# Three shares instead of two in the last expert layer, with the later placing between the tile slots

**Profiler page.** How to read it: one execution, slowest core, us unless ns; L and a number is a source line. 1 busy time by engine, 2 the same in 40 slices (tenths; PEclk the granted TensorE clock), 3 DMA queues, 4 the chain that set the end, 5 groups by cost and what they waited for, 6 DMA issues and landing times. The chain is left out here.

```text
span 1111.0 us, 15462 instructions
## 1 busy us (share of the span) xinstructions
PE 768.4 (69%) x3624; PEld 436.1 (39%) x3624; DVE 722.6 (65%) x2047; ACT 560.4 (50%) x1299; POOL 589.1 (53%) x639
## 2 busy tenths in 40 slices
PE   3682888656699999756648888888824349999600
PEld 2321555343466666422213333333313326666400
DVE  5657888694343334679569999999958463333533
ACT  1251211372255455357677777777745245455633
POOL 3102343255771171688228888888854767270174
PEclk9686555656899999977759999999965559999855
DMA  9400000000233252410000000000000024342132
GB/s 343 126 1 0 2 0 0 1 1 33 72 119 91 78 136 73 153 27 19 0 0 1 0 0 0 0 0 0 0 1 1 33 73 129 97 127 84 58 80 81
DMA packets 70894, 56.76 MB, mean 51 GB/s; under 512 B 5680, under 2 KB 66096, under 8 KB 70192
## 3 DMA queue, kind: packets, MB, share of 16 engines
q1 hardware_dynamic: 62352, 35.70, 10.9%
q0 software_dynamic: 8192, 16.79, 4.8%
q10 hardware_dynamic: 288, 3.54, 0.7%
HBM read 29.28 MB, written 26.74 MB: 50 GB/s over the span
## 5 line engine op out<-in xcount | busy, mean ns | idle before, releaser
L1290 POOL DMA_INDIRECT big<-made_rows,row_of x128 | 123.5, 965 | 174.0 <-issue 78.9
L1778 POOL TENSOR_TENSOR scratch<-scratch 128x512 f32<-128x512 f32 x128 | 160.7, 1271 | 71.3 <-ACT scratch L1748 36.1
L1405 DVE TENSOR_TENSOR scratch<-scratch,bank 128x256 f32<-128x256 f32 x160 | 67.2, 421 | 171.2 <-ACT scratch L1387 167.2
L1353 PE MATMUL bank<-experts_up,scratch 128*128 x320 | 167.9, 607 | 2.9 <-ACT scratch L1382 2.9
L1275 POOL DMA_INDIRECT sorted_rows<-big,row_of x128 | 124.6, 974 | 66.5 <-issue 36.9
L1692 DVE TENSOR_TENSOR_SCAN scratch<-bank,scratch 128x512 f32<-128x512 f32 x128 | 153.0, 1211 | 0.0
L1796 PE MATMUL bank<-scratch,pk 128*128 128x512 f32 x256 | 137.6, 621 | 1.2 <-POOL scratch L1778 0.4
L207 POOL TENSOR_TENSOR rstd<-var,pow_c 128x4 f32<-128x4 f32 x72 | 78.6, 1092 | 73.0 <-DVE var L190 39.3
L1741 ACT ACTIVATE bank<-big,scratch 128x512 f32 (+1 forms) x128 | 88.4, 691 | 53.9 <-DVE scratch L1692 53.4
L1387 ACT ACTIVATE scratch<-bank 128x256 f32<-128x256 f32 x160 | 61.3, 383 | 95.7 <-PE bank L1353 95.6
L1369 PE MATMUL bank<-experts_down,scratch 128*128 x640 | 98.6, 277 | 0.1
(11 more groups left out here) (265 smaller groups left out, 1530.8 us busy)
## 6 DMA issues: line engine op xcount, KB each, us to landing
scratch<-sorted_rows SPq DMA_DIRECT2D x40, 256.0 KB
made_rows<-scratch SPq DMA_DIRECT2D x40, 256.0 KB, 2.4
sorted_rows<-zeros SPq DMA_DIRECT2D x1, 3072.0 KB, 29.3
sorted_rows<-zeros SPq DMA_DIRECT2D x1, 2560.0 KB, 21.3
experts_up<-up ACTq DMA_DIRECT2D x1, 2304.0 KB, 10.2
xres<-x SPq DMA_DIRECT2D x4, 512.0 KB, 9.2
sorted_rows<-big,row_of POOLq DMA_INDIRECT x128, 2.2
big<-made_rows,row_of POOLq DMA_INDIRECT x128, 2.6
```

The lines of the kernel that those rows point to most:

```text
L1290: nc.gpsimd.indirect_dma_start(dst[k][:, t, :], None, made_d[n][h][:, :], bass.IndirectOffsetOnAxis(ap=row_of[:, k, t:t + 1], axis=0)).the ...
L1353: nc.tensor.matmul(bank[:, GU + o, :], xT2[:, o, :], experts_up[:, e, :], start=True, stop=True).then_inc(sg("gu_done"), 1)
L1778: nc.gpsimd.tensor_tensor(yc8[:, s % 8], sta[:, s % 4], cs[:, s % 4], ALU.mult).then_inc(sg("yc_ready"), 1)
```

**Old kernel.**

| what | value |
| --- | --- |
| time, median of 3 runs | 1114.7 us (1114.2 to 1117.26) |
| profiled execution, its own time | 1112.87 us |
| span of the profile | 1111.0 us |
| TensorE matmuls busy | 768.4 us (69%) |
| VectorE busy | 722.6 us (65%) |
| GpSimd busy | 589.1 us (53%) |
| ScalarE busy | 560.4 us (50%) |
| mean granted TensorE clock | 0.795 of full speed |
| last expert layer, 907.61 to 1046 us: TensorE busy in 950 to 1000 | 47.47 of 50 us, clock 0.97 |
| after the last slot: GpSimd busy in 1050 to 1075 | 18.91 of 25 us, TensorE 0 |

**Computes.**

```python
def _L1_ffn_ref(x, ln_gamma, ln_beta, router_w, gate_up_w, down_w):
    xn = _layernorm(x, ln_gamma, ln_beta)
    xf = xn.reshape(-1, D)
    logits = jnp.clip(xf @ router_w.T, -CLAMP, CLAMP)
    m = jnp.max(logits, axis=-1, keepdims=True)
    e = jnp.exp(logits - m)
    probs = e / (jnp.sum(e, axis=-1, keepdims=True) + ROUTER_EPS)
    probs = jnp.clip(probs, ROUTER_EPS, 1.0)
    topk_p, topk_i = jax.lax.top_k(probs, TOP_K)        # TOP_K = 2
    dense_gate = jnp.zeros((N, N_EXPERTS)).at[jnp.arange(N)[:, None], topk_i].add(topk_p)
    out = jnp.zeros_like(xf)
    for eid in range(N_EXPERTS):                         # N_EXPERTS = 8, D_FF = 256
        xe = xf * dense_gate[:, eid:eid + 1]
        gate, up = jnp.split(xe @ gate_up_w[eid].T, 2, axis=-1)
        out = out + (jax.nn.silu(gate) * up) @ down_w[eid].T
    return x + out.reshape(B, S, D)

x = x + _layernorm(_L1_ffn_ref(_layernorm(x, axis=-1), ...), axis=-1)
```

**Change tried.** The last expert layer gets three shares of 3, 3 and 2 batches (32 + 32 + 24 = 88 slots). The placing of the first share stays ahead of the slots; of the others only the clipped logits and the exponent stay there, and the rest is written as a Python generator whose steps are issued after the work of a slot: four steps a slot from slot 1 for the second share, three from slot 22 for the third. The rows of the second choice (ScalarE) come two a slot from slots 12 and 37, the rank matmuls after slots 7 and 30. The ranks of the later shares lie in the second of the two banks of the transposed rows, so that the transposes of this layer use one bank. The normalised input, the sums of both gathered results and the moments of the first five batches are issued between the slots from 58 and 61 on, one batch every six slots. A `yield` ends a step; in the functions not shown one was put after each instruction, and after every fourth scan.

```diff
-SHARES = (Shares(4, 4), Shares(3, 5))
+SHARES = (Shares(4, 4), Shares(3, 3, 2))
...
@@ -1118,7 +1118,9 @@
                 h = places_at(1, s, ROUTE_LAG)
                 if h is not None:
                     v.wait_ge(sg("lg_out"), BATCH + b + 1)
-                    place1(v, h)
+                    place1_keys(v, h)
+                    if h == 0:
+                        at_once(place1(v, 0))
...
@@ -1177,46 +1174,59 @@
                     if b >= 2:
                         pe.wait_ge(sg("lg_out"), BATCH + b - 1)
                     logits(pe, 1, b, L0B + b % 2)
-                h = places_at(1, s, ROUTE_LAG)
-                if h is not None:
-                    rank(pe, 1, h)
-            rank(pe, 1, SHARES[1].n - 1)
+                if places_at(1, s, ROUTE_LAG) == 0:
+                    rank(pe, 1, 0)
...
         def ranked(n, tl, k):
 
-            cols = bank[:, RANK_B[n], (k * TILES + tl.start) * EXPERTS:(k * TILES + tl.stop) * EXPERTS]
+            at = XT + 1 if n == 1 and tl.start else RANK_B[n]
+            cols = bank[:, at, (k * TILES + tl.start) * EXPERTS:(k * TILES + tl.stop) * EXPERTS]
             return cols.rearrange("p (t e) -> p t e", e=EXPERTS)
...
+        PLACE_FROM, PLACE_RATE = {1: 1, 2: 22}, {1: 4, 2: 3}
+        SECOND_FROM, RANK_AT = {1: 12, 2: 37}, {1: 7, 2: 30}
+        NORM_FROM, FINAL_FROM, FINAL_EVERY, FINAL_EARLY = 58, 61, 6, 5
+
+        def turned_at(n, m):
+
+            return XT + m % 2 if n == 0 else XT
...
@@ -1345,7 +1380,9 @@
                         pe.wait_ge(sg("experts_ready"), shares_before(n, SHARES[n].at.index(s)) + 1)
                     if m % 4 == 0:
                         pe.wait_ge(sg(f"rows_in{m // 4 % 2}"), dma0 + 16 * (r * (ROUND // 8) + m // 8 + 1))
-                    nc.tensor.transpose(bank[:, XT + m % 2, 0:P], xr[:, m // 4 % 2, m % 4, :], ident).then_inc(sg("x_turned"), 1)
+                    if n == 1:
+                        need(pe, "xT_in", s, at0)
+                    nc.tensor.transpose(bank[:, turned_at(n, m), 0:P], xr[:, m // 4 % 2, m % 4, :], ident).then_inc(sg("x_turned"), 1)
                 if has(n, s, 1):
                     o = (m - 1) % 2
                     e = loaded[s - 1]
@@ -1369,17 +1406,18 @@
                         i = nc.tensor.matmul(bank[:, YB + o, 0:H], hTb[:, o, c * P:(c + 1) * P], experts_down[:, e, c, :],
                                              start=(c == 0), stop=(c == 1))
                     i.then_inc(sg("y_done"), 1)
+                beside(s)
...
+        def place1_keys(v, h):
+            tl, of, wide = share_of(1, h)
+            vdo(v, nc.vector.tensor_scalar(of(lg), of(lg), -10000.0, 10000.0, ALU.max, ALU.min))
+            vdo(v, nc.vector.tensor_reduce(m32[:, 0, tl], of(lg), AX, ALU.max))
+            nc.vector.tensor_tensor(of(key), of(lg), wide(m32[:, 0]), ALU.subtract).then_inc(sg("key_ready"), 1)
+
         def place1(v, h):
             tl, of, wide = share_of(1, h)
             m1 = lambda k: m32[:, k, tl]
-            vdo(v, nc.vector.tensor_scalar(of(lg), of(lg), -10000.0, 10000.0, ALU.max, ALU.min))
-            vdo(v, nc.vector.tensor_reduce(m1(0), of(lg), AX, ALU.max))
-            nc.vector.tensor_tensor(of(key), of(lg), wide(m32[:, 0]), ALU.subtract).then_inc(sg("key_ready"), 1)
             v.wait_ge(sg("pr_ready"), 1 + h + 1)
             vdo(v, nc.vector.tensor_reduce(m1(0), of(pr), AX, ALU.add))
+            yield
             vdo(v, nc.vector.tensor_scalar(m1(0), m1(0), 1e-8, None, ALU.add))
+            yield
             vdo(v, nc.vector.reciprocal(m1(1), m1(0)))
+            yield
             vdo(v, nc.vector.tensor_tensor(of(pr), of(pr), wide(m32[:, 1]), ALU.mult))
+            yield
             vdo(v, nc.vector.tensor_scalar(of(pr), of(pr), 1e-8, 1.0, ALU.max, ALU.min))
+            yield
             vdo(v, nc.vector.tensor_copy(of(key), of(pr)))
-            for step in PLACING:
-                step(v, 1, h)
-                if step is second_choice:
-                    weights(v, 1, h)
+            yield
+            yield from first_choice(v, 1, h)
+            yield from second_choice(v, 1, h)
+            yield from weights(v, 1, h)
+            yield from count_rows(v, 1, h)
+            yield from sorted_places(v, 1, h)
             for b in SHARES[1].batches(h):
                 for t in range(b * TPB, (b + 1) * TPB):
                     i = nc.vector.tensor_scalar(xe[0][:, t, :], rows1[:, t, :], gain[:, 0, t:t + 1], None, ALU.mult)
-                i.then_inc(sg("xe0_ready"), 1)
+                    if t == (b + 1) * TPB - 1:
+                        i.then_inc(sg("xe0_ready"), 1)
+                    yield
+            yield from tile_experts(v, 1, h)
+
+        def final_steps(v, b):
+            four = slice(b * TPB, (b + 1) * TPB)
+            v.wait_ge(sg(f"back{b}"), 2 * 16 * 2 * TPB)
+            v.wait_ge(sg("x_normed"), b + 1)
+            for k in range(2):
+                vdo(v, nc.vector.tensor_tensor(f_res[:, four, :], f_res[:, four, :], xe[k][:, four, :], ALU.add))
+                yield
+            stats(v, f_res, b)
+            yield
+            last_asked[b] = moments(v, b * TPB, (b + 1) * TPB)
+            yield
+
+        def final_slot_vector(v, s):
+
+            b, j = divmod(s - FINAL_FROM, FINAL_EVERY)
+            if 0 <= b < FINAL_EARLY and j < 4:
+                if j == 0:
+                    finals[b] = final_steps(v, b)
+                next(finals[b])
+
+        finals = {}
+
+        def place_slot_vector(v, s):
+
+            for h in range(1, SHARES[1].n):
+                if s >= PLACE_FROM[h]:
+                    if h not in placing:
+                        placing[h] = place1(v, h)
+                    for _ in range(PLACE_RATE[h]):
+                        if next(placing[h], "done") == "done":
+                            break
+            final_slot_vector(v, s)
+
+        placing = {}
 
         last_asked = {}
 
         def moe1_vector(v):
-            experts_vector(v, 1)
+            experts_vector(v, 1, lambda s: place_slot_vector(v, s))
             for s in range(BATCH + 2):
-                if s < BATCH:
-                    four = slice(s * TPB, (s + 1) * TPB)
-                    v.wait_ge(sg(f"back{s}"), 2 * 16 * 2 * TPB)
-                    v.wait_ge(sg("x_normed"), s + 1)
-                    for k in range(2):
-                        vdo(v, nc.vector.tensor_tensor(f_res[:, four, :], f_res[:, four, :], xe[k][:, four, :], ALU.add))
-                    stats(v, f_res, s)
-                    last_asked[s] = moments(v, s * TPB, (s + 1) * TPB)
+                if FINAL_EARLY <= s < BATCH:
+                    at_once(final_steps(v, s))
...
-                    i.then_inc(sg("xe1_ready"), 1)
+                        if t == (b + 1) * TPB - 1:
+                            i.then_inc(sg("xe1_ready"), 1)
+                        yield
 
             flow_scalar(act, "scan", f_res,
                         lambda s, asked: route_slot_scalar(act, s, asked, share, second_rows), ROUTE_LAG)
-            experts_scalar(act, 1)
+            turning = {}
+
+            def place_slot_scalar(s):
+                for h in range(1, SHARES[1].n):
+                    if s >= SECOND_FROM[h]:
+                        if h not in turning:
+                            turning[h] = second_rows(h)
+                        for _ in range(2):
+                            if next(turning[h], "done") == "done":
+                                break
+                if s >= NORM_FROM and (s - NORM_FROM) // FINAL_EVERY < FINAL_EARLY:
+                    b, j = divmod(s - NORM_FROM, FINAL_EVERY)
+                    if j < TPB:
+                        t = b * TPB + j
+                        i = nc.scalar.activation(f_res[:, t, :], xres[:, t, :], ACT.Identity, bias=shift[:, t:t + 1],
+                                                 scale=rstd[:, t:t + 1])
+                        if j == TPB - 1:
+                            i.then_inc(sg("x_normed"), 1)
+
+            experts_scalar(act, 1, place_slot_scalar)
             for s in range(-1, BATCH + 1):
-                if s + 1 < BATCH:
-                    layer_norm(f_res, xres, s + 1).then_inc(sg("x_normed"), 1)
+                if FINAL_EARLY <= s + 1 + FINAL_EARLY < BATCH:
+                    layer_norm(f_res, xres, s + 1 + FINAL_EARLY).then_inc(sg("x_normed"), 1)
...
         def moe1_tensor(pe):
             route_tensor(pe)
-            experts_tensor(pe, 1)
+            experts_tensor(pe, 1, lambda s: [rank(pe, 1, h) for h in range(1, SHARES[1].n) if s == RANK_AT[h]])
```

More of the change, by code:

```diff
@@ L995, in front_vector @@
                     for step in PLACING:
-                        step(v, 0, h)
+                        at_once(step(v, 0, h))
             asked_of["memory"] = (branch, fresh)
@@ L999, in front_vector @@
             for h in range(SHARES[0].n):
-                weights(v, 0, h)
+                at_once(weights(v, 0, h))
         def shared_product(v, b):
```

(32 more changed lines are left out.)

5 lines of the change are left out of this document (removed).

**Predicted.** TensorE was taken to pace the slots at 1.64 us and GpSimd's gathers, 1.25 us apart, to bound what follows. The terms -30 + 13 - 2 + 8 = -11 us gave 1103 us, range 1093 to 1115.

**Outcome.** Faster: a run takes 0.6% less time than it did.

The changed kernel takes 1110.1 us, median of 11 runs (1103.0 to 1112.2), against 1116.7 us for the kernel before beside it (11 runs, 1113.5 to 1118.5). The ratio is 0.994, with a 95% interval of 0.992 to 0.996: faster by 6.6 us. Timed once more, with the last of the experiments, it took 1108.3 us (12 runs), ratio 0.993 (0.990 to 0.996).

A forecast was written before the change was run, and what follows sets the result against it.

The forecast's parts named there:

- a sum of gains and losses of -11 us: Over the last expert layer: -30 for gathers, +13 for slots, -2 at the start, +8 for work between slots.
- the smaller last share: Behind the last slot: 20 tiles become 8, so 24 of 40 gathers at 1.25 us move under the slots, -30 us.
- The eight more slots of a third share: In the last layer's slots: a third share adds eight slots at 1.64 us each, +13 us.
- the wait for rows between shares: Between shares: second share's scatters start later but are 24 instead of 40, so the wait stays about as it was.
- The allowance of 8 us for work between the slots: Inside the slots: 2 us placing overrun, 3 us rank matmuls and their wait, 3 us ScalarE's extra rows and early sums.
- The start: Ahead of the first slot: the first share's last scatter still limits it, so the first big matmul comes perhaps 2 us sooner.
- The strongest way to a slower kernel: In the slots: in-order VectorE waits for a late gather or rank, stopping all engines; 20 us more, 1123 us; slower 0.13.

**Why the forecast had the direction right and the size too large.**

The kernel got faster by 6.6 us; the forecast was 1103 us, from a sum of gains and losses of -11 us on the 1114.7 us known then. Of the 7.1 us between 1103 and the measured 1110.1, 2.0 lie in the kernel before itself, whose median over more runs is 1116.7 us, and 4 in the sum (-11 against -7.0 in the traces, from the first scatter of the last layer to the end); the rest is rounding and the difference between -7.0 in the traces and -6.6 in the timed runs.

**The main cause of the gain is the smaller last share, as forecast.** The last layer works its rows off in tile slots of 128 rows, share by share. GpSimd gathers the results of a share only when its last slot is stored, and the last share fell from 20 tiles of tokens to 8. Its gathers took 20.3 us after the last slot instead of 49.3: -29.1 us, forecast -30. The eight more slots of a third share cost 13.1 us at 1.64 us each, as forecast. Three shares put into the kernel before with nothing else changed give at least the whole gain: that kernel took 1105.2 us, ratio 0.988 (0.982 to 0.993), and from the first scatter of the last layer to the end 239.9 us, against 249.7 before and 242.8 with the whole change.

**The step that failed was that the wait for rows between shares would stay about as it was.** The reason given was that a share has fewer rows to scatter, 24 scatters instead of 40. The sum had no term for a second boundary between shares, and the first one got longer. Where a share ends, SyncE issues the first load of the next one behind a store, so the transposes wait for it even when the rows were scattered long before. At the new, second boundary two tiles' matmuls stood 6.28 us apart instead of 1.64, and the slots lost 6.4 us. With this load alone put ahead of the store, the loss was gone and the changed kernel took 1102.9 us, ratio 0.986 (0.982 to 0.990), with the slots 6.6 us shorter. At the first boundary the loss grew from 4.5 to 9.0 us: the second share's rows are now weighted between the slots, GpSimd could begin their scatters only at 935.08 us, and the last was issued at 964.21; for 3.0 us after the store the load stood waiting for it. Behind this wait the matmuls also ran at a granted clock of 0.50 of full speed, against 0.66 at the boundary of the kernel before. Together the two boundaries are about 11 us that the sum did not have.

About 2 us of the second boundary are the DMA's: the load was followed by the first transpose after 5.14 us while GpSimd's gathers of the first share ran, after 2.98 us in the kernel with nothing but the three shares, where GpSimd was idle, and after 3.10 us when, without the early sums, the gathers were made to wait. The Trainium skill, page "DMA: Bandwidth & Descriptors", section "Issuing engines are not separate DMA queues", says that DMAs started by ScalarE, SyncE or GpSimd run on the same 16 DMA engines and interleave. By that rule a load of SyncE slows beside gathers of GpSimd, and the traces agree, 5.14 against 3.10 us. Another 1.7 us by which this boundary cost more than with three shares alone go with TensorE's clock: the two distances behind the wait were 2.91 and 2.11 us at a granted clock of 0.66 over the first 3 us, against 1.72 and 1.63 us at 1.00.

**The allowance of 8 us for work between the slots was too large.** The waits for rank matmuls cost 1.4 us, and hardly anything else shows: the placing left VectorE only 0.09 us of idle time ahead of a product where it was densest, yet the matmuls there stayed 1.63 to 1.72 us apart but for the rank waits, and from the 66th tile on, where most of the early sums lie, they stay 1.64 us apart. So 6.6 us of the allowance hid more than half of the 11 us that were missing; that the forecast came as near as it did is in part luck. The sum as measured is -29.1 + 13.1 - 2.8 + 1.4 + 11.0 = -6.4 us, and the stretch moved by -7.0.

**The start moved as forecast**, by -2.8 us (forecast -2), because the first share's last scatter sets it, not the placing: it is issued at 904.57 us, and the first big matmul follows at 910.74, behind its landing and the load of the rows. Against three shares with all placing ahead, placing between the slots earned 7.3 us at the start (43.5 against 50.8 us) and lost 10 us in the slots (159.6 against 149.6 us; 4.7 at the first boundary, 3.9 at the second, 1.4 at the ranks). So in these traces what the change adds to the three shares did not pay for itself: it cost 2.9 us, of which 1.7 us go with the clock at the second boundary. The timed intervals do not settle it: 0.982 to 0.993 for three shares alone, 0.992 to 0.996 and, in a second timing, 0.990 to 0.996 for the whole change.

**The early sums moved nothing that the trace shows.** With the sums and moments of all batches put back behind the last slot, the stretch was 242.8 us as well: VectorE and ScalarE then work off the earlier batches while GpSimd still gathers the last share. In timed runs that kernel took 1105.9 us, ratio 0.988 (0.984 to 0.992), so a small cost of the early sums is not ruled out. The forecast had counted no gain from them.

**The strongest way to a slower kernel, VectorE standing still inside the slots for late gathers, did not come.** The gathers had landed when the sums were issued: VectorE was idle only 0.5 us in all ahead of the ten additions between the slots.

**What to carry to other kernels.**

When work is cut into one more share, count the boundary as a term of its own: look in the trace of the kernel before at what the existing boundary costs (here 4.5 us), and at which queue issues the first load of the next share, and behind what. Moving work off the start of a pipeline into its slots can delay what the next share needs; compare the moment at which its input is complete with the moment at which the pipeline reaches it. Changing the shares alone is a cheap run that tells what the rest of a change is worth.

**What the runs showed of the hardware that was not expected.**

Of the four waits for rows at a boundary between shares that are set side by side here, TensorE's clock fell after three and stayed up after one. Busy time in the stretch behind the wait at the second boundary (us, each engine's busy us, granted clock, DMA share, GB/s), for the changed kernel:

```profile
1029.00:1032.00 3.00, 2.63 (x9) 1.70 (x10) 0.37 (x1) 1.07 (x4) 2.08 (x4) 0.66 0.20 51
```

Behind the same boundary with three shares put into the kernel before and nothing else changed:

```profile
1027.00:1030.00 3.00, 3.00 (x16) 1.93 (x17) 0.62 (x2) 1.38 (x5) 0.00 (x0) 1.00 0.04 8
```

Behind it in the kernel without early sums whose first gathers were held until the load had come:

```profile
1022.50:1025.50 3.00, 3.00 (x11) 2.06 (x12) 0.71 (x2) 1.21 (x4) 0.00 (x0) 0.73 0.03 7
```

And behind the one boundary of the kernel before:

```profile
962.00:965.00 3.00, 3.00 (x11) 2.28 (x12) 0.71 (x2) 1.31 (x4) 0.00 (x0) 0.66 0.01 3
```

After 4.5 us of waiting the granted clock is 0.66 of full speed over the next 3 us, a mix of its two levels, 1.2 and 2.4 GHz, and two tiles' matmuls that stand 1.64 us apart elsewhere stand 2.91 us apart. With three shares alone, after a wait of 2.2 us, it is 1.00. But with the gathers held the wait was 2.4 us, the clock 0.73 and the next two distances 2.15 and 2.87 us, and in the kernel before a wait of 2.5 us was followed by 0.66 and by distances of 2.44 and 2.58 us. Waits of 2.2 and 2.4 us are nearly alike, so why the clock stayed up in the one case is open. The Trainium skill, page "TensorE: Matmul & The Clock Gate", section "HAM oscillation — how this bites in real kernels", says that waits for DMA between stretches of matmuls can let the array fall back to half clock, so that the next stretch begins slowly; the changed kernel's second boundary agrees, 2.91 and 2.11 us of distance where 1.64 is usual, and the case with a clock of 1.00 after its wait shows that it need not.

The 6 us by which the traces differ ahead of the last layer arise where the clock differs too: the first scatters of the first expert layer start 0.7 us apart (257.0 and 257.7 us), its first big matmuls 6.3 us apart. The same sixteen matmuls ahead of the first expert layer, in the timeline of the kernel before:

```profile
298.49 2.02 PE L1036 MATMUL bank<-experts_down,scratch 128*128 128x128 f32 x16 [0.78 <-ACT big L1016]
```

and of the changed kernel:

```profile
301.36 3.75 PE L1036 MATMUL bank<-experts_down,scratch 128*128 128x128 f32 x16 [0.78 <-ACT big L1016]
```

2.02 us against 3.75 us: in one execution the clock had risen, in the other it was still at 1.2 GHz (granted 0.93 and 0.50 in 296 to 306 us). What decides that in an execution was not tried.
